# Mask sums in couples of two pairs among the attention sums of a graph layer

### What does this kernel compute?

```python
h = relu(layernorm(x))
type_sum = adj @ h                      # the mask sums; they serve three terms
attn_a = sigmoid([type_sum, h] @ Wa.T + ba)
attn_b = sigmoid([type_sum, h] @ Wb.T + bb)
hs = h @ W_sa
scores = (hs @ a_left)[:, None] + (hs @ a_right)[None, :]
e = where(adj != 0, exp(-leaky_relu(scores, 0.01)), 0)
x_a = (e / (sum(e, axis=1, keepdims=True) + 1e-5)) @ hs
x_b = adj @ (h @ W_gcnb) + b_gcnb       # = type_sum @ W_gcnb + b
out = x + sigmoid(attn_a * x_a + attn_b * x_b)
```

### What does the change do?

The pairs of a group's mask sums no longer stand at 16 places each, but at 8 places, two pairs at each. The last place of a group is still `ENDS[g]`, and a place is still moved to the end of an attention group where none stands there. In group 3 the places go from 26, 27, 28, ... 41 to 27, 29, ... 41; in group 5 from 61, 62, 63, 65, 67, ... 83 to 62, 63, 68, 71, 74, 77, 79, 83. The loads of the mask tiles follow the new places, since they read the same list.

```diff
     for g in range(2, NG):
         lo, hi = ENDS[g - 1], ENDS[g]
-        spots = [lo + 1 - (-(i + 1) * (hi - lo - 1) // PG) for i in range(PG)]
+
+        spots = [lo + 1 - (-(i + 1) * (hi - lo - 1) // (PG // 2)) for i in range(PG // 2)]
         for b in range(lo + 1, hi):
             if b % PG == PG - 1 and b not in spots:
-                spots[spots.index(b + 1)] = b
-        for q, b in enumerate(spots):
-            AFTER[b].append((g, q))
+                spots[min(i for i, c in enumerate(spots) if c > b)] = b
+        for i, b in enumerate(spots):
+            AFTER[b] += [(g, 2 * i), (g, 2 * i + 1)]
     CONV = BEFORE + [c for a in AFTER for c in a]
```

### What does the profiler show before the change?

How to read it: one execution, slowest core, us unless ns; L and a number is a source line. 1 busy time by engine, 2 the same in 40 slices (tenths; PEclk the granted TensorE clock), 3 DMA queues, 4 the chain that set the end, 5 groups by cost and what they waited for, 6 DMA issues and landing times.

```text
span 673.8 us, 8971 instructions
## 1 busy us (share of the span) xinstructions
PE 641.4 (95%) x2967; PEld 434.5 (64%) x3016; DVE 517.7 (77%) x926; ACT 397.5 (59%) x603; POOL 378.7 (56%) x204
## 2 busy tenths in 40 slices
PE   4599899999999999999999999999999999999996
PEld 2144576666676676666667677667666676667785
DVE  3976799767787687758877699796965787666694
ACT  5576667564664745547555576564764665654662
POOL 4556455645475446644466456865576447544493
PEclk9799999999999999999999999999999999999999
DMA  8698976776677756966687555974688666776340
GB/s 330 216 329 304 357 255 174 256 227 211 196 253 267 234 191 221 326 191 216 192 281 271 180 174 179 344 251 162 210 275 275 205 203 221 263 234 206 102 148 32
DMA packets 45982, 154.35 MB, mean 229 GB/s; under 512 B 6256, under 2 KB 6896, under 8 KB 45936
## 3 DMA queue, kind: packets, MB, share of 16 engines
q1 hardware_dynamic: 22464, 79.70, 35.8%
q10 hardware_dynamic: 23472, 74.09, 32.7%
HBM read 149.56 MB, written 4.21 MB: 228 GB/s over the span
## 4 chain that ended last, share of the span: by engine, by line
PE 87%; DVE 4%; DMA 4%; issue 2%; ACT 1%; POOL 1%; DVEq 0%; ACTq 0%
PE attn_ps L782 16%; PE attn_ps L783 16%; PE attn_ps L784 16%; PE conv_ps L766 15%; PE conv_ps L765 13%; PE post_ps L793 7%; DMA raw<-in_adjt 2%; PE attn_ps L765 1%; DVE junk L580 1%; DMA xin<-in_x 1%; PE attn_ps L766 1%; DVE g_all L613 1%; PE post_ps L819 1%; DMA wst<-in_wsat 1%; DVE s_lo L628 0%
## 5 line engine op out<-in xcount | busy, mean ns | idle before, releaser
L360 POOL TENSOR_TENSOR esum<-esum,g_all 128x1024 f32<-128x1024 f32 x120 | 294.9, 2457 | 241.6 <-DVE g_lo L620 240.4
L620 DVE TENSOR_TENSOR g_lo<-g_all,g_hi 128x1024 fp32r<-128x1024 f32 x128 | 199.6, 1560 | 78.1 <-ACT g_hi L443 77.7
L443 ACT ACTIVATE g_hi<-g_all 128x1024 fp32r<-128x1024 f32 x128 | 135.1, 1056 | 176.4 <-PE attn_ps L784 162.2
L782 PE MATMUL attn_ps<-g_hi,x_hi 128*128 128x512 f32 x512 | 210.6, 411 | 1.5 <-DVE s_lo L628 1.5
L783 PE MATMUL attn_ps<-g_hi,x_lo 128*128 128x512 f32 x512 | 200.2, 391 | 0.0
L784 PE MATMUL attn_ps<-g_lo,x_hi 128*128 128x512 f32 x512 | 199.9, 390 | 0.0
L613 DVE SCALAR_TENSOR_TENSOR g_all<-e_ps,cap,raw 128x512 f32<-128x512 f32 x256 | 178.9, 739 | 18.2 <-ACT e_ps L436 12.3
L436 ACT ACTIVATE e_ps<-lbc,nr 128x512 f32<-128x512 f32 x256 | 166.1, 678 | 29.6 <-DVE g_all L613 20.1
L766 PE MATMUL conv_ps<-raw,xl 128*128 128x512 bf16 x448 | 173.3, 387 | 3.5
L765 PE MATMUL conv_ps<-raw,xh 128*128 128x512 bf16 x403 | 156.7, 389 | 2.2 <-DMA raw<-in_adjt 2.1
L782 PEld LDWEIGHTS attn_ps<-g_hi,x_hi 128*128 128x128 f32 x512 | 96.1, 188 | 25.2 <-issue 1.9
(11 more groups left out here) (66 smaller groups left out, 462.6 us busy)
## 6 DMA issues: line engine op xcount, KB each, us to landing
raw<-in_adjt SPq DMA_DIRECT2D x128, 512.0 KB, 4.5
raw<-in_adjt ACTq DMA_DIRECT2D x128, 512.0 KB, 3.8
xres<-in_x SPq DMA_DIRECT2D x8, 512.0 KB, 6.8
xin<-in_x ACTq DMA_DIRECT2D x14, 256.0 KB, 6.3
xg<-in_x SPq DMA_DIRECT2D x7, 512.0 KB, 7.3
out<-xres SPq DMA_DIRECT2D x7, 512.0 KB, 3.9
lbc<-l_scratch ACTq DMA_DIRECT2D x8, 256.0 KB, 5.6
wraw<-in_weights ACTq DMA_DIRECT2D x1, 514.0 KB, 6.8
```

The lines of the kernel that those rows point to most:

```text
L360: pool.tensor_tensor(s, s, src, ALU.add).then_inc(esum_done, 1)
L443: act.activation(g_hi[:, p % RH, :, :], g_all[:, p % RG, :, :], ACT.Copy).then_inc(ghi_done, 1)
L620: dve.tensor_tensor(g_lo[:, p % RH, :, :], g_all[:, p % RG, :, :], g_hi[:, p % RH, :, :].bitcast(F32), ALU.subtract).then_inc(glo_done, 1)
L782: pe.matmul(attn_ps[:, f, :], x_hi[:, j, cols], hi, start=(j == 0), stop=False)
```

### How fast was the old version?

| | before |
|---|---|
| time, median of 3 | 676.23 us |
| profiled execution | 675.8 us, span 673.8 us |
| TensorE busy | 641.4 us, 95% |
| VectorE busy | 517.7 us, 77% |
| ScalarE busy | 397.5 us, 59% |
| GpSimd busy | 378.7 us, 56% |
| mean granted TensorE clock | 0.995 |
| share of TensorE in the chain that ended last | 87% |
| TensorE busy from 180 to 260 us | 79.47 of 80 us |
| TensorE busy from 330 to 430 us | 97.95 of 100 us |
| longest wait of TensorE for an adjacency tile | 2.1 us, once |

### Did it help?

New time over old: 0.9965, so close to no change.

The changed kernel took 675.47 us (median of 20 runs, 671.78 to 678.05) against 677.48 us before (20 runs, 674.61 to 680.76); the ratio is 0.9965, 95% interval 0.9948 to 0.9982, that is 1.2 to 3.5 us less. The profiled execution has a span of 673.0 us (before: 673.8).

A forecast was written before the change was run, and what follows sets the result against it. The prediction took TensorE's stream as the limit: 676.2 us less about 1 us, for 48 fewer stretches of mask products at 0.01 to 0.02 us each, gave 675.2 us, with a range of 672.8 to 678.6 us.

The forecast's parts named there:

- TensorE sets the pace there: Where the change acts, TensorE is busy almost without a gap, about 80 to 640 us, and never waits for g_lo.
- The size of the gain: At changes between attention and mask products: 48 fewer mask stretches at 0.01 to 0.02 us each, 0.5 to 1 us.
- a couple at a group's end may take away the 1.5 us wait for s_lo: At a group's end, a couple covers 3.6 instead of 1.8 us of the s_hi and s_lo chain, perhaps removing that wait.
- three mask buffers carry a couple: A couple uses two of three adjacency-tile buffers; two attention pairs, 5.5 us, give the next time to land.
- The way to a slower kernel: Two attention pairs take VectorE 6.1 us, TensorE 5.5; 48 couples each losing 0.6 gives about 705 us; slower chance 0.12.

### Why was the prediction right or wrong?

The main cause of the measured outcome: TensorE loses time whenever it goes from the fp32r products of an attention pair (12) to those of a mask pair (8, fp16 weights against the mask in bf16) and back, and putting the mask pairs in couples halves the stretches of mask products there from 96 to 48. Where it acts, from attention pair 8 to 118, TensorE took 521.85 us before and 519.91 us after, 1.94 us less, 0.040 us for each stretch saved. The measured ratio of 0.9965 (0.9948 to 0.9982), 1.2 to 3.5 us, holds that. With the couples at their places but the first mask pair of each put between the two halves of the attention pair ahead, so that there were 96 stretches again, 1.70 of the 1.94 us were lost again; with mask and attention products of one type and 96 stretches as before, pairs 8 to 118 took 518.94 us, and neither kind of step was slow at a change. In that kernel the type of the weights and the type, tile and stride of the moving operand changed together, so which of them costs is open.

- That TensorE sets the pace there, so that what its stream saves counts in full: right. The gain of 1.94 us in its stream stands inside the interval of the times.
- The size of the gain: the step that failed. The prediction took a cycle of one attention and one mask pair (4.56 us), subtracted 20 steps inside the two runs (4.55 us), and so priced a change there and back at 0.01 to 0.02 us, 0.5 to 1 us in all. It measured 0.040 us, 1.94 us in all. The steps it took as undisturbed were not: the first five attention steps behind a mask pair take 231, 235, 228, 234 and 231 ns, and only the later ones 227. Four of these five were among the ten steps that gave the price of an attention step, so some 24 of the 39 ns that these steps and the first mask step (241 ns against 226) lose stood on both sides of the subtraction. What was left was about the last digit of the times read, 0.01 us.
- The time, 675.2 us with a range of 672.8 to 678.6, was near the measured 675.47 us partly by chance: the median of the kernel before was 677.48 us over 20 runs against the 676.23 from which the prediction counted down, and the gain was larger than forecast.
- That a couple at a group's end may take away the 1.5 us wait for s_lo: it did not. The wait stands in the trace after as before.
- That three mask buffers carry a couple: right. TensorE's only wait for a mask tile, 3.6 us, lies ahead of 80 us and so ahead of where the change acts.
- The way to a slower kernel, that two attention pairs in a row outrun VectorE, which makes g_lo: it did not happen. No wait for g_lo came up, and also where couples stand up to five pairs apart (pairs 59 to 84) the part took 108.84 us against 109.11.

### What carries over to other kernels?

Where TensorE is the limit and its stream mixes element types, put products of one type side by side as far as the buffers of the operands allow; the price here was 0.040 us for a change there and back, so it is worth a look only where there are many. To price a change from a trace, take the undisturbed pace from the middle of a long run, not from steps just behind the change, and compare the stretch between two fixed products: its six parts agreed to 0.1 us on what the change was worth, where whole executions scattered by 6 us.

### What did the runs show of the hardware that was not expected?

- The slowness of a change lasts: behind mask products the first five attention steps are slow (24 ns in all in the medians), and behind attention products the first mask step is (241 against 226 ns). With mask and attention products of one type, neither is (226 to 227 ns).
- The first fp16 weight load behind an fp32 one has 0.26 us of idle ahead of it, with 48 changes as with 96, and starts 0.45 us behind the load before it, where loads otherwise follow at 0.23; the first fp32 load behind fp16 ones follows at 0.23. Yet the change to fp16 costs only 15 ns on the products. fp16 loads take 96 ns, fp32 ones 188. The Trainium skill, "TensorE: Matmul & The Clock Gate", section "Weight-path perf modes — Fast Weight Load (FWL) and DoubleRow", says that a faster way of loading weights, measured at about twice the speed, is on for 128 weights of a type other than FP32; the two durations agree. Whether the switch between the two ways is what holds the load back, no run here shows.
- The types hardly differ in pace: at a granted clock of 1.00, 512 columns take 227 ns in fp32r and 226 ns with fp16 weights and the mask moving in bf16.
- A short wait near the end of the kernel went with a fall of the granted clock in one execution and not in another. With the mask pairs dealt into the attention pairs in two parts, TensorE waited 1.6 us for GpSimd's row sums, the clock was then 0.50 (1.2 GHz) from 668 to 674 us, and from pair 118 to the end it took 43.2 us. The kernel before waited 1.5 us at that place, kept 1.00 (2.4 GHz) and took 40.7 us.
